# Gate and up products of a ternary FFN by Strassen's seven block products, on integers

**Profiler page.** One profiled execution on the slowest core, in us unless ns is written; L12 is line 12 of the kernel. 1 busy time (PEld: TensorE's weight loads), 2 busy tenths in 40 slices (PEclk: granted clock), 3 DMA queues, 4 the chain that ended last, 5 costly groups with the idle time before them and its releaser, 6 DMA issues.

```text
span 3762.0 us, 58015 instructions; the slowest of 8 cores (3742.0 to 3762.0 us)
## 1 busy us (share of the span) xinstructions
PE 3675.9 (98%) x24128; PEld 1984.9 (53%) x24128; DVE 681.7 (18%) x1152; ACT 1486.6 (40%) x1187; POOL 82.8 (2%) x205
## 2 busy tenths in 40 slices
PE   6999999999999999999999999999999999999999
PEld 4778877777654444444444444444444444444444
DVE  4655543332220000000000000000000000000000
ACT  3333567777853333333332222233333333322221
POOL 0000000000000000000000000000000000000000
PEclk9999999999999999999999999999999999999999
DMA  9761211111344444444455566644444444456653
GB/s 225 211 186 70 102 69 69 55 49 46 109 150 156 147 155 157 148 154 151 151 186 198 173 190 190 184 151 154 149 157 154 149 156 147 155 167 180 190 185 109
DMA packets 95487, 553.78 MB, mean 147 GB/s; under 512 B 11008, under 2 KB 15104, under 8 KB 37888
## 3 DMA queue, kind: packets, MB, share of 16 engines
q1 hardware_dynamic: 74368, 503.92, 39.1%
q0 software_dynamic: 11648, 29.37, 4.2%
q10 hardware_dynamic: 9216, 16.78, 1.7%
HBM read 512.28 MB, written 50.33 MB: 150 GB/s over the span
## 4 chain that ended last, share of the span: by engine, by line
PE 92%; DMA 4%; DVE 2%; issue 1%; ACT 1%; POOL 0%; DVEq 0%; ACTq 0%; POOLq 0%
PE u_ps L783 23%; PE g_ps L783 23%; PE d_ps L802 22%; PE o_ps L731 6%; PE s L713 6%; PE qb L688 5%; PE kvp L645 3%; PE kvp L636 3%; DMA x1s<-x_scr 2%; DMA Wkv<-wkv_in 1%; DVE xr L457 1%; DMA out<-x1s 1%; PE xtr L616 1%; ACT etb L584 0%; PE qb L701 0%
## 5 line engine op out<-in xcount | busy, mean ns | idle before, releaser
L559 ACT ACTIVATE sg<-stg 128x2048 bf16<-128x2048 f32 x384 | 731.5, 1907 | 1174.8 <-PE d_ps L802 557.2
L802 PE MATMUL d_ps<-sg,pT 128*128 128x512 bf16 x4096 | 894.5, 382 | 22.1 <-DVE x1s L529 22.1
L783 PE MATMUL u_ps<-xqT,sg 128*128 128x512 bf16 x4096 | 905.0, 379 | 0.0
L783 PE MATMUL g_ps<-xqT,sg 128*128 128x512 bf16 x4096 | 905.0, 379 | 0.0
L802 PEld LDWEIGHTS d_ps<-sg,pT 128*128 128x128 bf16 x4096 | 402.2, 98 | 514.2 <-issue 37.2
L783 PEld LDWEIGHTS u_ps<-xqT,sg 128*128 128x128 bf16 x4096 | 400.3, 98 | 483.8
L783 PEld LDWEIGHTS g_ps<-xqT,sg 128*128 128x128 bf16 x4096 | 400.3, 98 | 483.2
L584 ACT ACTIVATE etb<-s 128x1024 bf16<-128x1024 f32 x544 | 533.4, 1021 | 220.5 <-PE s L713 219.1
L524 DVE TENSOR_TENSOR pT<-u_ps,g_sb 128x1024 bf16<-128x1024 f32 x128 | 156.8, 1225 | 1589.0 <-PE u_ps L783 1589.0
L598 ACT ACTIVATE g_sb<-g_ps 128x1024 bf16<-128x1024 f32 x128 | 131.0, 1023 | 636.3 <-PE g_ps L783 636.3
L731 PE MATMUL o_ps<-Vt,etb 128*128 128x129 bf16 x4352 | 345.0, 220 | 14.6 <-DVE xr L457 12.2
(11 more groups left out here) (45 smaller groups left out, 767.8 us busy)
## 6 DMA issues: line engine op xcount, KB each, us to landing
stg<-w_g SPq DMA_DIRECT2D x128, 1024.0 KB, 5.7
stg<-w_u SPq DMA_DIRECT2D x128, 1024.0 KB, 5.7
stg<-w_d SPq DMA_DIRECT2D x128, 1024.0 KB, 5.7
xst<-x_tiles SPq DMA_DIRECT2D x32, 1024.0 KB, 8.4
xr<-x_tiles SPq DMA_DIRECT2D x16, 1024.0 KB, 4.8
x_scr<-xr SPq DMA_DIRECT2D x16, 1024.0 KB, 4.0
x1s<-x_scr POOLq DMA_DIRECT2D x64, 256.0 KB, 8.0
out<-x1s ACTq DMA_DIRECT2D x64, 256.0 KB, 8.7
```

The source lines that it names most:

```text
L559: s.activation(sg[n % NSG][:], stg[n % NSTG][:], AF.Sign).then_inc(sg_ok, 1)
L783: i = te.matmul(ps[:, 512 * hf:512 * hf + 512].rearrange("p (t n) -> p t n", t=4), w[:, 128 * c:128 * c + 128], xqT3[:, 4 * hf:4 * hf + 4, ...
L802: i = te.matmul(dps[t][:], pT[:, TOK * hc + 128 * t:TOK * hc + 128 * t + 128], w[:, 512 * cc:512 * cc + 512], start=(it == 0 and cc == 0), ...
```

**Old kernel.**

| | before |
|---|---|
| times of 3 runs, us | 3969.11, 3768.47, 4296.73 |
| profiled execution, us | 3763.6 |
| its span, slowest core, us | 3762.0 |
| cores, us | 3742.0 to 3762.0 |
| granted TensorE clock, mean of a core | 0.995 to 0.998 |
| TensorE (PE) busy | 3675.9 us, 98% |
| weight load (PEld) busy | 1984.9 us, 53% |
| VectorE (DVE) busy | 681.7 us, 18% |
| ScalarE (ACT) busy | 1486.6 us, 40% |
| chain that ended last | PE 92%, DMA 4%, DVE 2% |
| gate and up matmuls | 2 x 4096, 379 ns each, 905.0 us busy a set |
| down matmuls | 4096, 382 ns each, 894.5 us busy |
| ScalarE sign of a tile | 384, 1907 ns each |
| ScalarE silu, 128x1024 | 128, 1023 ns each |
| store of an output slice, issue to landing | 64, 256 KB, 8.7 us |
| DMA, mean over the span | 147 GB/s, 553.78 MB |

**Computes.**

```python
x = x + attn(layernorm(x), ...)          # causal, 16 heads, 4 key/value groups
x = x + ffn(layernorm(x), W_g, W_u, W_d)
# ffn:
xq = activation_quant(rms_norm(x))       # round(s*x) / s, s = 127 / max|x| per token
g = silu(xq @ sign(W_g).T)               # 2048 -> 8192
u = xq @ sign(W_u).T                     # 2048 -> 8192
return (g * u) @ sign(W_d).T             # 8192 -> 2048
```

**Change tried.** Gate and up are computed from unscaled integers with one level of Strassen's scheme (in a form with weight and token block sums). A block `m` is a pair of hidden tiles of gate or of up: its two tiles, two halves of the contraction and two halves of the group's tokens give seven products of 8 matmuls (56) in place of 64. VectorE adds the weight blocks (three operations a block, on the signed bf16 tiles) and the token blocks (five operations a group). It recombines the seven products in float32; two of them are first copied from PSUM by ScalarE (`copy`), and the token scale `rr` is multiplied in. The seven products and the down banks go round the 8 PSUM banks. The 8192 hidden columns are taken in two halves, so that `pT` holds 4096: the down product of the first half is stored with the residual added (`d_x2`), and that of the second half adds it. There are 6 signed tiles and 8 output slices. The quantization of the last token tile is put among the first blocks. The output slices lie in the memory of the recombination's buffers.

```diff
-DTILE = HT // 4
-PERGRP = 2 * HT + NQ * DTILE
-NW = NGRP * PERGRP
+NH = 2 * NGRP
+DT = 8
+PERH = 64 + NQ * DT
+NW = NH * PERH
...
 NSTG = 3
-NSG = 4
+NSG = 6
 NETB = 6
-NSL = 7
+NSL = 8
...
+    sgp = [SB(f"sgp{i}", 2 * E, BF16, sgp_at[i]) for i in range(NSG // 2)]
+    sg = [sgp[i // 2][:, E * (i % 2):E * (i % 2) + E] for i in range(NSG)]
+    ssum = [SB(f"ssum{i}", 5120, BF16, P + 10240 * i) for i in range(2)]
+    pT = [SB(f"pT{ht}", TOK, BF16, K + 2048 * ht if ht < 14 else P + 20480 + 2048 * (ht - 14))
+          for ht in range(32)]
+    Cc = SB("Cc", 2048, F32, K + 45056)
+    gs = SB("gs", 2048, BF16, K + 53248)
+    c4, c5 = [SB(f"c{4 + i}", 512, F32, K + 57344 + 2048 * i) for i in range(2)]
+    rr = SB("rr", TOK, F32, P + 81920)
+    x1s = [SB(f"x1s{i}", 512, F32, K + 45056 + 2048 * i) for i in range(NSL)]
...
+    uses = []
+    for hi in range(NH):
+        for m in range(32 * hi, 32 * hi + 32):
+            uses += [("m", m, k) for k in range(7)]
+            if m == 6:
+                uses += [("x", NO - 1, half) for half in range(2)]
+        uses += [("d", s, 0) for s in range(32 * hi, 32 * hi + 32)]
+    uidx = {use: i for i, use in enumerate(uses)}
...
+    FREE = (0, 1, 2, 7, 5, 0, 8)
...
                 y.wait_ge(xq_out[1], 16 * GT // 2 * (grp + 1))
-                y.dma_start(out=xqT3, in_=d_xq[GT * grp:GT * grp + GT].transpose([1, 0, 2])
-                            ).then_inc(xqT_in, 16)
+                for blk, kh, th in ((B11, 0, 0), (B22, 1, 1), (B12, 0, 1), (B21, 1, 0)):
+                    src = d_xq[GT * grp + 4 * th:GT * grp + 4 * th + 4][:, :, 1024 * kh:1024 * kh + 1024]
+                    y.dma_start(out=blk[:].rearrange("p (t n) -> p t n", t=4),
+                                in_=src.transpose([1, 0, 2])).then_inc(xqT_in, 16)
...
                 gp.tensor_tensor(qs[:, 8:9], qs[:, 3:4], qs[:, 7:8], ALU.mult).then_inc(pool_ok, 1)
+            for j in range(NO - 1):
+                rstd2(j)
             def load_slice(s):
+                hi, q, t = s // 32, s // 8 % 4, s % 8
+                if q == 0:
+                    gp.wait_ge(post_ok, STEPS * 32 * (hi + 1))
...
-                    gp.wait_ge(p_ok, HT * (grp + 1))
-                gp.dma_start(out=x1s[s % NSL][:], in_=d_x1[GT * grp + t][:, 512 * q:512 * q + 512]
+                src = (d_x1, d_x2)[hi % 2]
+                gp.dma_start(out=x1s[s % NSL][:], in_=src[GT * (hi // 2) + t][:, 512 * q:512 * q + 512]
                              ).then_inc(sl_in[s % NSL], 16)
...
+            token_sums = ((B1, B11, B22, ALU.add), (B6, B11, B12, ALU.add), (B7, B21, B22, ALU.add),
+                          (B12, B12, B22, ALU.subtract), (B21, B21, B11, ALU.subtract))
+            def token_sum(grp, i):
+                o, a, b, op = token_sums[i]
+                if i == 0:
+                    v.wait_ge(xqT_in, 64 * (grp + 1))
+                v.tensor_tensor(o[:], a[:], b[:], op).then_inc(b_ok, 1)
...
+            def weight_sum(m, x):
+                w, o = sgp[tn(m) // 2 % 3][:], ssum[m % 2][:]
+                w4 = w.rearrange("p (t h n) -> p t h n", t=2, h=2)
+                v.wait_ge(sg_ok, tn(m) + 2)
+                if x == 0:
+                    i = v.tensor_tensor(o[:, 0:2048].rearrange("p (t n) -> p t n", t=2),
+                                        w4[:, :, 0, :], w4[:, :, 1, :], ALU.add)
+                elif x == 1:
+                    i = v.tensor_tensor(o[:, 2048:3072], w[:, 0:1024], w[:, 3072:4096], ALU.add)
+                else:
+                    i = v.tensor_tensor(o[:, 3072:5120], w[:, 2048:4096], w[:, 0:2048], ALU.subtract)
+                i.then_inc(ws_ok, 1)
+            def next_sum(m, x):
+                if (m + 1) % 32:
+                    weight_sum(m + 1, x)
+            def post(m):
+                M4, M2, M1, M3, M6, M5, M7 = [bank("m", m, k)[:] for k in range(7)]
+                up, pair, n, pr = m % 2, m // 2, STEPS * m, 7 * m
+                next_sum(m, 1)
+                v.wait_ge(prod_ok, pr + 2)
+                v.wait_ge(cp_ok, 2 * m + 1)
+                if up:
+                    v.wait_ge(si_ok, 2 * pair + 1)
+                elif m % 32 == 0 and m:
+                    for i in range(NSL):
+                        v.wait_ge(o_out[i], 16 * 4 * (m // 32))
+                v.tensor_tensor(C21, c4[:], M2, ALU.add).then_inc(post_ok, 1)
+                next_sum(m, 0)
+                v.wait_ge(prod_ok, pr + 3)
+                if up:
+                    v.wait_ge(si_ok, 2 * pair + 2)
+                if m:
+                    v.wait_ge(post_ok, n)
+                v.tensor_tensor(C11, c4[:], M1, ALU.add).then_inc(post_ok, 1)
+                v.wait_ge(post_ok, n + 2)
+                v.tensor_tensor(C22, C11, C21, ALU.subtract).then_inc(post_ok, 1)
+                v.wait_ge(prod_ok, pr + 4)
+                v.wait_ge(post_ok, n + 3)
+                v.tensor_tensor(C22, C22, M3, ALU.add).then_inc(post_ok, 1)
+                next_sum(m, 2)
+                v.wait_ge(prod_ok, pr + 5)
+                v.wait_ge(post_ok, n + 4)
+                v.tensor_tensor(C22, C22, M6, ALU.add).then_inc(post_ok, 1)
+                v.wait_ge(post_ok, n + 5)
+                if up:
+                    v.tensor_tensor(pT[2 * (pair % 16) + 1][:], Cc[:, 1024:2048], gs[:, 1024:2048],
+                                    ALU.mult).then_inc(post_ok, 1)
+                else:
+                    if m % 64 == 0:
+                        v.wait_ge(rr_in, 16 * (m // 64 + 1))
+                    v.tensor_tensor(Cc[:, 1024:2048], Cc[:, 1024:2048], rr[:], ALU.mult
+                                    ).then_inc(post_ok, 1)
+                v.wait_ge(cp_ok, 2 * m + 2)
+                v.tensor_tensor(C12, c5[:], M3, ALU.add).then_inc(post_ok, 1)
+                v.wait_ge(prod_ok, pr + 7)
+                v.tensor_tensor(C11, C11, M7, ALU.subtract).then_inc(post_ok, 1)
+                v.wait_ge(post_ok, n + 8)
+                v.tensor_tensor(C11, C11, c5[:], ALU.subtract).then_inc(post_ok, 1)
+                v.wait_ge(post_ok, n + 9)
+                if up:
+                    v.tensor_tensor(pT[2 * (pair % 16)][:], Cc[:, 0:1024], gs[:, 0:1024],
+                                    ALU.mult).then_inc(post_ok, 1)
+                else:
+                    v.tensor_tensor(Cc[:, 0:1024], Cc[:, 0:1024], rr[:], ALU.mult).then_inc(post_ok, 1)
+            for hi in range(NH):
+                for x in (1, 0, 2):
+                    weight_sum(32 * hi, x)
+                if hi == 0:
+                    for half in range(2):
+                        xq_evict(NO - 2, half)
+                for m in range(32 * hi, 32 * hi + 32):
+                    if m == 15:
                         for i in range(2):
                             v.wait_ge(x1_out[i], 16 * NO // 2)
                             v.wait_ge(xq_out[i], 16 * NO // 2)
-                    v.tensor_tensor(pT[:, TOK * ht:TOK * ht + TOK], ups[ht % 2][:], gsb[ht % 2][:],
-                                    ALU.mult).then_inc(p_ok, 1)
-                for s in range(32 * grp, 32 * grp + 32):
-                    v.wait_ge(d_ok, s + 1)
-                    v.wait_ge(sl_in[s % NSL], 16 * (s // NSL + 1))
-                    v.tensor_tensor(x1s[s % NSL][:], dps[s % 8][:], x1s[s % NSL][:],
-                                    ALU.add).then_inc(ev_ok, 1)
+                    post(m)
+                    if 1 <= m <= 4:
+                        quant(NO - 1, m - 1)
+                    if m == 6:
+                        for half in range(2):
+                            xq_evict(NO - 1, half)
+                for q in range(NQ):
+                    for t in range(8):
+                        s = 32 * hi + 8 * q + t
+                        v.wait_ge(d_ok, s + 1)
+                        v.wait_ge(sl_in[s % NSL], 16 * (s // NSL + 1))
+                        tok = GT * (hi // 2) + t
+                        v.scalar_tensor_tensor(x1s[s % NSL][:], bank("d", s, 0)[:], rq[:, tok:tok + 1],
+                                               x1s[s % NSL][:], ALU.mult, ALU.add).then_inc(ev_ok, 1)
+                    if hi == 1 and q == 0:
+                        for i in range(5):
+                            token_sum(1, i)
         @block.scalar
         def _(s):
...
             def sign(n):
                 s.wait_ge(w_in[n % NSTG], 16 * (n // NSTG + 1))
                 if n >= NSG:
-                    grp, i = (n - NSG) // PERGRP, (n - NSG) % PERGRP - 2 * HT
-                    if i >= 0 and i % DTILE == DTILE - 1:
-                        s.wait_ge(d_ok, 32 * grp + 8 * (i // DTILE + 1))
+                    hi, i = (n - NSG) // PERH, (n - NSG) % PERH
+                    q, it = (i - 64) // DT, (i - 64) % DT
+                    if i < 64:
+                        s.wait_ge(prod_ok, 7 * (32 * hi + i // 2 + 1))
+                    elif it == DT - 1:
+                        s.wait_ge(d_ok, 32 * hi + 8 * (q + 1))
...
+            def copy(m, which):
```

(201 more changed lines are left out.)

63 lines of the change are left out of this document (26 added, 37 removed).

**Outcome.** New time over old: 0.9511, so faster.

The kernel after the change takes 3586.65 us (median of 4 executions; 3567.15, 3572.87 and 3600.44 us are the ones compared below). Against the kernel before, the ratio is 0.9511, with a 95% interval of 0.9473 to 0.9548. The profiled execution took 3600.44 us.

The account below looks back on a forecast made before the run. The prediction took TensorE, 98% busy, to bound the FFN. From 3764 us it took 221 for matmuls and 22 for the slice wait, and added 60 for losses: 3581 us, given as 3580, range 3510 to 3700.

Parts of the forecast that it names:

- the 60 us: Whole kernel: losses added back to the forecast time, 35 us for VectorE and 25 us for start and passages.
- 1024 matmuls that TensorE no longer makes: FFN gate and up: seven products for eight leave 7168 of 8192 matmuls, at 0.216 us each, 221 us less.
- The wait for an output slice: FFN down product: eight output slices for seven should end TensorE's wait for a slice, 22.1 us less.
- VectorE in the way, 35 us: FFN blocks: with so little room VectorE cannot make up what it loses, 35 us added.
- The sum of 12.0: VectorE in a block: sums, float32 operations and dependent waits add to 12.0 us, just under TensorE's 12.1.
- the ring of eight banks: PSUM in the FFN: TensorE can run one block ahead, so the order of waits inside a block should cost little.
- The start and the passages from down to gate, 25 us: FFN: last quantization competes with recombination, and at three passages the first recombination waits for slice stores; 25 us added.
- The bf16 sums at float32 pace: VectorE, rival: sums of 2048 take 2.3 us, a block 14.7 us, the kernel near 3880 us; chance of slower 0.06.

**Why the prediction was right, and which of its terms were not.**

The forecast was 3580 us, in 3510 to 3700, and the median is 3586.65. The gain was rightly seen and sized. About as much as the 60 us that were taken off it was lost, but not where the forecast put it; that the two were alike in size is luck.

**The cause of the gain: 1024 matmuls that TensorE no longer makes.** The forecast took them as 221 us, at the 0.216 us between matmuls. With the seventh product of every block made twice, which puts the 1024 back and leaves all else of the change, the FFN of a core at full clock grew from 2448.0 to 2667.9 us and the kernel went back to 3787.57 and 3823.72 us, beside 3764.73 to 3788.94 of the kernel before. The FFN of the kernel before, without the 22.1 us that it waited for output slices, is 2672.5 us (2694.6 - 22.1): the sums, the copies, the recombination and the two halves thus cost next to nothing, as long as they stay beside TensorE.

**The wait for an output slice: right in its size.** It was 22.1 us on the slowest core with seven slices and is gone with eight. That the eighth slice did it is not shown: no run changed the number of slices alone, and in the kernel before the wait also fell, to 2.4 to 6.1 us, when small stores were added that made its cores reach the FFN at different times. Together with the matmuls that makes 243 us; without the stores discussed below, the kernel took 3520.3 us, 248 less than the 3768.47 of the kernel before.

**VectorE in the way, 35 us: wrong.** The forecast added up 12.0 us of VectorE's work for a block of 12.1, and concluded that it could not make up what it lost. With one more sum of 2048 in each block VectorE worked without a pause, 12.23 us a block, of which the added sum took 1.32; the forecast's work thus needs 10.9 us. The sum of 12.0 went wrong in the joints between operations: where the next operation does not depend on the last, it starts some 0.08 us before the last one's recorded end (a sum of 1.22 us is followed after 1.13 to 1.14), and a dependent one follows after 0.1, not 0.16. The room is 1.2 us in 12.1. TensorE waited 8.8 us for VectorE in the whole FFN. That the ring of eight banks, which lets TensorE run a block ahead, hid the order of the waits fits this; no run changed the ring.

**The start and the passages from down to gate, 25 us: too much.** All of TensorE's waits in the FFN came to 12.4 us on the slowest core, the 8.8 for VectorE and these among them. The recombination did wait 5 to 7 us for the stores of the output slices, but TensorE had free banks to go on; its longest wait for VectorE was 1.2 us.

**The bf16 sums at float32 pace: did not come about.** A sum of 2048 took 1219 ns, not the 2.3 us of that rival. The Trainium skill, "VectorE: DVE Perf Modes", section "The perf-mode tier table (the rule you actually need)", gives a two-tensor operation of 2048 elements in SBUF 1224 ns in bf16 and 2293 in float32. The trace agrees with the first; the change has no float32 one of that size.

**What the forecast left out: the 16 stores of the token scale, 4 bytes a partition.** They cost 47 us or more. Without them the kernel took 3520.3 us instead of 3567 to 3600, its eight cores within 6 us of one another; on another chip, stores of 512 bytes in the same places gave 3520.79 and 3525.99 us beside 3602.93 to 3617.51 of the changed kernel. Put alone into the kernel before, they brought the same standstills, and two of four cores came to the FFN at 1101 us in place of 1067. Shown are two effects of the stores: instruction packets in the DMA queues take longer (118 of 741 over 2 us, none without the stores), and TensorE stands still in the attention, for up to 45.6 us on a core, with the clock at half behind every standstill of over 4 us there. That TensorE stands still because it runs out of instructions is the likely link between them, and is not shown. So the forecast was met because a term of 60 us that largely was not there stood for another that it did not know.

On the slowest core of the profiled execution one part is another thing: its clock was 0.81 from 60 to 250 us, before its first small store at 396.8. That is some 36 us by estimate (190 x 0.19), about half of the 77 us by which this core reached the FFN late; no run explains it, and it did not recur in the second profile of the same kernel, whose slowest core kept its clock up to 365 us and still reached the FFN at 1152.53 us.

**What to carry to other kernels.**

Count what a product scheme adds against the time of one block on each engine, and add operations by the distance of their starts where the trace shows it; work that stayed under TensorE's block was nearly free here, with 12.4 us of waits for it and for all else in an FFN of 2454.5. A tiny transfer is not free because it carries few bytes: keep stores of single 4-byte columns out of a stretch in which TensorE goes through instructions fast, or make each row of the store wide (512 bytes cost nothing here; no width between was run). The attention had some 13 matmuls a microsecond; on the slowest core of the changed kernel two of the 16 stores fell into the FFN, at under 5 a microsecond, and no wait for issue is recorded there. And after any change compare the stretches that it did not touch.

**What the runs showed of the hardware.**

Instructions come in DMA queues of their own, whose packets the profile page of the changed kernel counts on the same 16 DMA engines as the data:

```profile
q8 instruction: 195, 3.19, 0.4%
q14 instruction: 93, 0.76, 0.1%
```

Between 365 and 1060 us, over 8 cores, the trace of the kernel before has 760 instruction packets, none over 2 us. With the 4-byte stores, 118 of 741 took longer, up to 7.8 us; without them, none of 760; with 512-byte stores, none of 759; with the 4-byte stores in the kernel before, 73 of 368 on the four cores that are read. On one core of the changed kernel a store was issued at 511.01 us, an instruction packet that started at 513.5 took 6.75 us, and TensorE stood still for 4.50 us until 525.23:

```profile
511.01 0.43 SPq L318 DMA_DIRECT2D r_scr<-rq  x1
...
525.23 0.59 PE L906 MATMUL s<-Q,Kt 128*128 128x512 bf16 x1 [4.50 <-issue]
```

That the stores make packets long is shown by the runs without them. How they do so is not, and neither is the step from a long packet to a standstill. The packet above ends at 520.3 us, and TensorE stops at 520.7. During the standstill of 7.33 us on the slowest core of the second profile the trace has no DMA packet at all, of data or of instructions, and the longest on the slowest core of the first, of 7.04 us, has no instruction packet of over 2 us in the 10 us before it. For a late supply of instructions speaks that standstills recur at the same place of TensorE's program: on seven cores of three profiles with the small stores, between 761 and 777 us, one begins behind the same 16,481 recorded matmuls and weight loads of TensorE.

The Trainium skill, "Runtime: NRT & Kernel Launch", section "Instruction fetch mechanics", says that instructions are refilled in blocks of 16 KiB by a DMA queue of the sequencer's, and that the cost of a block boundary is mostly hidden; here 584 of the 760 packets of the kernel before are of 16,384 bytes. If the standstills are such refills that came late, their cost was not hidden with the small stores.

The Trainium skill, "DMA: Bandwidth & Descriptors", section "Specifications", says that transfers below 512 bytes are done by reading and rewriting memory. The runs with 4 and with 512 bytes fall on the two sides of that, but no run here shows that step or where the limit lies.
